# Reordering an early-fusion layer: DMA hops before weight loads, one load moved to GpSimd, splits and sums in another order

## What was changed

Six things move; the arithmetic stays, and only three copies' engines and the places in the lists differ. SyncE's `up_load`s stand behind the hop of tile 21 and are spread among later hops. `lora_A` is loaded by GpSimd, `lora_B` too, of which 15 of 16 matrices earlier; two of the four rearranging copies of `lora_A` go to VectorE and ScalarE. VectorE's `sums`, `refine` and `lo_tile1` change places. In the opening ScalarE's statistics are cut in three, and TensorE's mask sums stand behind products.

```diff
             def up_load(s):
-                if s < NTXT - 1:
-                    sp.wait_ge(w1_free, 2 * s + 2)
-                else:
-                    sp.wait_ge(gemm_ok, T1)
+                sp.wait_ge(gemm_ok, T1)
...
-                if g == T1 - 1:
-                    for i in range(2):
-                        sp.wait_ge(up_out[i], 64)
-                    sp.wait_ge(bi_out, 32)
-                    up_load(0)
-                    up_load(1)
                 store_mid(g - 1)
...
             nat2(T1 + 3)
-            up_load(2)
+            for i in range(2):
+                sp.wait_ge(up_out[i], 64)
+            sp.wait_ge(bi_out, 32)
+            up_load(0)
             store_mid(T1 - 1)
             hop(T1 + 2)
             nat2(T1 + 4)
+            up_load(1)
             hop(T1 + 3)
             nat2(T1 + 5)
-            up_load(3)
             hop(T1 + 4)
+            up_load(2)
             store_out(T1)
...
+                if g == T1 + 2:
+                    up_load(3)
# GpSimd
             for q in range(NQ):
                 if q % QB:
                     other_factors(q)
+                if q == NQ - 3:
+                    pool.wait_ge(wave_ok, NM)
+                    pool.dma_start(bl_nat[:, 0:NLORA - 1, :, :],
+                                   lora_B[0:NLORA - 1].rearrange("n (p c) r -> p n c r", c=OPB)).then_inc(lb_in, 16)
+            pool.wait_ge(r_ok, NQ)
+            pool.wait_ge(l_ok, NQ)
+            pool.dma_start(a_nat[:, :, :], lora_A.rearrange("n (r q) i -> (n r) q i", q=NQR)).then_inc(la_in, 16)
+            pool.dma_start(bl_nat[:, NLORA - 1, :, :], lora_B[NLORA - 1].rearrange("(p c) r -> p c r", c=OPB)).then_inc(lb_in, 16)
...
-            for q in range(NQR):
-                if q == NQR - 1:
-                    pool.wait_ge(aperm_ok, 1)
-                G.tensor_copy(a_perm[q], a_nat[:, q, :].rearrange("p (k j) -> p j k", j=KC)).then_inc(aperm_ok, 1)
+            for q in (0, NQR - 1):
+                ins = G.tensor_copy(a_perm[q], a_nat[:, q, :].rearrange("p (k j) -> p j k", j=KC))
...
# ScalarE: opening; `stats` is now mean + spread + root
             hi_weight(1)
+            mean(0)
+            hi_tile1(1)
             center(3)
-            hi_tile1(1)
+            spread(0)
             modes_out(0, 4, 0)
             hi_weight(2)
+            mean(1)
             center(4)
             hi_weight(3)
-            stats(0)
+            spread(1)
...
             center(7)
-            stats(1)
+            root(0)
+            root(1)
# ScalarE, tiles from 2 on
-                if g == T1 - 5:
-                    low_rank_loads()
...
+                if g == T1 - 5:
+                    act.wait_ge(la_in, 16)
+                    S.activation(a_perm[2], a_nat[:, 2, :].rearrange("p (k j) -> p j k", j=KC), ACT.Copy).then_inc(aperm_ok, 1)
                 if g < T1 - 2:
                     stats(g)
# VectorE
                 elif g == 3:
                     refine(g - 1)
-                    factors(1)
+                    build(1)
+                    raw_turns(TURNS[g])
                     lo_tile1(4)
-                    sums(1)
-                    raw_turns(TURNS[g])
                     turns(TURNS[g])
                     build(2)
...
                     elif len(blocks) == 2:
+                        if blocks[0] % QB == 1:
+                            refine(g - 1)
                         build(blocks[0])
-                        refine(g - 1)
-                        factors(blocks[1])
+                        if blocks[0] % QB != 1:
+                            refine(g - 1)
                         lo_tile1(g + 1)
-                        sums(blocks[1])
+                        build(blocks[1])
                     else:
+                        if blocks[0] % QB == 1:
+                            refine(g - 1)
                         build(blocks[0])
-                        refine(g - 1)
+                        if blocks[0] % QB != 1:
+                            refine(g - 1)
...
                     lo_tile1(g + 1)
+                    dve.wait_ge(la_in, 16)
+                    V.tensor_copy(a_perm[1], a_nat[:, 1, :].rearrange("p (k j) -> p j k", j=KC)).then_inc(aperm_ok, 1)
# TensorE
             weight_tile(3)
-            block_sums(6)
             pe.wait_ge(k_ev, 1)
             quarter(1, 0)
+            block_sums(6)
             weight_tile(4)
+            quarter(0, 1)
             block_sums(7)
-            quarter(0, 1)
...
-                        if k == KC - 1:
+                        if k == (KC - 3 if g == 3 else KC - 1):
                             for q in TAPS.get(g, ())[1:]:
                                 tap_products(q)
```

More of the change, by code:

```diff
@@ L216, in build_fusion_layer @@
         tr_ok, hi_ok, lo_ok = sem("tr_ok"), sem("hi_ok"), sem("lo_ok")
-        w1_free = sem("w1_free")
         gemm_ok, main_ok, acc_free = sem("gemm_ok"), sem("main_ok"), sem("acc_free")
@@ L627, in _ @@
             pool.wait_ge(la_in, 16)
-            for q in range(NQR):
-                if q == NQR - 1:
-                    pool.wait_ge(aperm_ok, 1)
-                G.tensor_copy(a_perm[q], a_nat[:, q, :].rearrange("p (k j) -> p j k", j=KC)).then_inc(aperm_ok, 1)
-            pool.wait_ge(lb_in, 16)
+            for q in (0, NQR - 1):
+                ins = G.tensor_copy(a_perm[q], a_nat[:, q, :].rearrange("p (k j) -> p j k", j=KC))
+                if q == 0:
+                    then(ins)
+                else:
+                    ins.then_inc(aperm_ok, 1)
+            pool.wait_ge(lb_in, 32)
             for c in range(OPB):
@@ L692, in hi_tile2, with mean @@
                 S.activation(d_hi[t % 2][:, :, :], dT[:, :, :], ACT.Copy).then_inc(hi_ok, 1)
-            def stats(t):
+            def mean(t):
                 f = t % 8
@@ L702, in stats, with spread, root @@
                 then(S.activation(rest[:, :], h_t[BUF[t]][:, :], ACT.Copy, scale=-1.0 / D, accum_out=sc[:, f, 0:1]))
+            def spread(t):
+                f = t % 8
+                rest = d_t[0] if t < T1 + 2 else spare
                 then(S.activation(rest[:, :], h_t[BUF[t]][:, :], ACT.Square, bias=sc[:, f, 0:1], accum_out=sc[:, f, 1:2]))
+            def root(t):
+                f = t % 8
                 S.activation(sc[:, f, 2:3], sc[:, f, 1:2], ACT.Sqrt, bias=half_pi[:, 2:3], scale=1.0 / D)\
                  .then_inc(st_ok[t // T1], 1)
+            def stats(t):
+                mean(t)
+                spread(t)
+                root(t)
             def normal(t):
@@ L790, in _ @@
             waves(0, first=False)
[L792 to L796, removed]
             def shared_hi():
@@ L1477, in a_gating @@
                     pe.wait_ge(g8_ok, 1)
-                    pe.wait_ge(aperm_ok, NQR)
+                    pe.wait_ge(aperm_ok, NQR - 1)
                     pe.wait_ge(bslo_ok, 2)
@@ L1525, in _ @@
                         ins.then_inc(gemm_ok, 1)
-                    elif g == T1 - 1:
-                        ins.then_inc(w1_free, 1)
                     if g <= T1 - 5:
```

## What the kernel has to compute

```python
h = _L0_tok_ref(log_dt, x, B, inv_A_real, A_imag, 1024)      # 128 rows of taps for each of 16 channels
#   K = 2 * einsum('chn,hnl->chl', Cc, exp(dtA * ell)).real  # H=128, N=64, L=1024
h = concatenate([h, txt], axis=1)                            # (16, 160, 1024)
h = h + einsum('bsk,nk->bsn', layernorm(h), weight * elem_mask)
h = h + ffn(layernorm(h))
# ffn(x): x @ kernel + bias
#   A_eff = einsum('bn,nri->bri', gate, lora_A)    # 16 LoRAs of rank 32, gated per batch
#   B_eff = einsum('bn,nor->bor', gate, lora_B)
#   + B_eff (A_eff x) + lora_B_shared (lora_A_shared x)
```

## Where the time went without the edit

| | |
|---|---|
| median of three runs | 610.27 us (609.41 to 613.34) |
| the profiled execution | 608.87 us, span 606.8 us |
| TensorE matmul (PE) busy | 565.9 us, 93% |
| VectorE (DVE) busy | 397.7 us, 66% |
| ScalarE (ACT) busy | 300.9 us, 50% |
| GpSimd (POOL) busy | 79.0 us, 13% |
| chain that ended last | PE 67%, DVE 23%, issue 4%, DMA 3%, ACT 2% |

### Its profile

How to read it: one execution, slowest core, us unless ns; L and a number is a source line. 1 busy time by engine, 2 the same in 40 slices (tenths; PEclk the granted TensorE clock), 3 DMA queues, 4 the chain that set the end, 5 groups by cost and what they waited for, 6 DMA issues and landing times.

```text
span 606.8 us, 8471 instructions
## 1 busy us (share of the span) xinstructions
PE 565.9 (93%) x3270; PEld 492.3 (81%) x3270; DVE 397.7 (66%) x617; ACT 300.9 (50%) x511; POOL 79.0 (13%) x139
## 2 busy tenths in 40 slices
PE   2699998898999998998999979999999999999996
PEld 2699787777888786886974769999999999999995
DVE  6875979999799999635257866455545554555422
ACT  2788327736834843254567874445434543454010
POOL 5881012021002103107100000000000000000000
PEclk9889999999999999998999989999999999999999
DMA  8750123333533317199714798544445334542301
GB/s 314 289 168 2 70 70 104 105 104 105 173 105 116 127 57 212 45 327 325 256 65 125 179 261 198 134 120 117 121 136 167 115 105 133 163 122 70 100 39 70
DMA packets 52661, 85.17 MB, mean 140 GB/s; under 512 B 5147, under 2 KB 38299, under 8 KB 52494
## 3 DMA queue, kind: packets, MB, share of 16 engines
q1 hardware_dynamic: 50414, 80.44, 43.5%
q10 hardware_dynamic: 2208, 4.19, 1.8%
HBM read 42.67 MB, written 31.47 MB: 122 GB/s over the span
## 4 chain that ended last, share of the span: by engine, by line
PE 67%; DVE 23%; issue 4%; DMA 3%; ACT 2%; SPq 1%; DVEq 0%; ACTq 0%
PE acc L1389 16%; PE acc L1391 16%; PE acc L1390 16%; DVE rtmp L1091 3%; PE tp L1389 3%; PE tp L1390 3%; PE tp L1391 3%; DVE d_lo L986 3%; DVE right L1091 2%; PE side L1414 2%; DVE right L1112 2%; DVE left L1115 2%; DVE h_t L1040 2%; DMA m_nat<-in_L_attn_mask_dram 1%; PE tp L1366 1%
## 5 line engine op out<-in xcount | busy, mean ns | idle before, releaser
L1389 PE MATMUL acc<-w_hi,d_hi 128*128 128x512 f32 (+3 forms) x672 | 250.2, 372 | 12.5 <-DVE d_lo L986 8.8
L1391 PE MATMUL acc<-w_hi,d_lo 128*128 128x512 f32 (+3 forms) x672 | 242.9, 361 | 0.0
L1390 PE MATMUL acc<-w_lo,d_hi 128*128 128x512 f32 (+3 forms) x672 | 242.4, 361 | 0.0
L1389 PEld LDWEIGHTS acc<-w_hi,d_hi 128*128 128x128 f32 x672 | 127.7, 190 | 31.9 <-DVE d_lo L986 11.5
L1391 PEld LDWEIGHTS acc<-w_hi,d_lo 128*128 128x128 f32 x672 | 127.6, 190 | 19.0
L1390 PEld LDWEIGHTS acc<-w_lo,d_hi 128*128 128x128 f32 x672 | 127.9, 190 | 9.8
L754 ACT ACTIVATE kst<-side 128x512 f32<-128x512 f32 x32 | 19.1, 597 | 69.1 <-PE side L1414 68.9
L1009 DVE STREAM_TRANSPOSE dT<-q_t 128x1024 f32<-128x1024 f32 x20 | 45.6, 2279 | 5.1 <-DMA q_t<-d_t 4.5
L615 POOL TENSOR_TENSOR ltmp<-c_im,lead 128x1024 f32<-128x1024 f32 x12 | 26.1, 2175 | 171.6 <-DVE left L1115 171.6
L1391 PE MATMUL tp<-w_hi,d_lo 128*128 128x256 f32 x160 | 45.1, 282 | 0.0
L1389 PE MATMUL tp<-w_hi,d_hi 128*128 128x256 f32 x160 | 45.1, 282 | 0.0
(11 more groups left out here) (196 smaller groups left out, 853.0 us busy)
## 6 DMA issues: line engine op xcount, KB each, us to landing
q_t<-d_t SPq DMA_DIRECT2D x80, 128.0 KB, 3.4
out_dram<-h_t SPq DMA_DIRECT2D x19, 512.0 KB, 3.8
taps<-kst SPq DMA_DIRECT2D x16, 512.0 KB, 4.2
h_t<-taps SPq DMA_DIRECT2D x16, 512.0 KB, 3.3
mid_x<-h_t SPq DMA_DIRECT2D x16, 512.0 KB, 5.0
h_t<-mid_x SPq DMA_DIRECT2D x16, 512.0 KB, 4.8
m_nat<-in_L_attn_mask_dram SPq DMA_DIRECT2D x8, 512.0 KB, 7.3
w_nat<-in_L_attn_weight_dram SPq DMA_DIRECT2D x8, 512.0 KB, 5.7
```

The source lines that it names most:

```text
L1389: mm(dst, l_hi, r_hi, start=start, stop=False)
L1390: mm(dst, l_hi, r_lo, start=False, stop=False)
L1391: return mm(dst, l_lo, r_hi, start=False, stop=stop)
```

## On the chip

The changed kernel takes 589.12 us (median of 4 runs, 588.42 to 589.73), the kernel before 610.07 us beside it. One of the later executions of the kernel before, which were taken beside the experiments, took 1133.71 us, a slow run that no ratio here uses.

The account below looks back on a forecast made before the run. TensorE, busy 93% of its span, was taken to bound the kernel, leaving only idle and low-clock time to win. Junction 4, LoRA 4, tables 4 and opening 1.5 sum to 13.5 us: 610.3 to 596.8, predicted 597 us (590 to 604).

Parts of the forecast that it names:

- the chance of 0.87: Whole kernel: the chance given to a result faster by over 1%, against 0.10 within 1% and 0.03 slower.
- the tables: From 90 to 150 us, VectorE nearly full: moved sums and earlier splits let TensorE start sooner, 4 us.
- Reordering takes no work off VectorE: Table building: VectorE's work stays, so only 4 us is won, the rest of 8.8 us d_lo waits returning as sum waits.
- The opening: Start of the kernel: of 12.6 us waiting for mask sums, 8.3 is the first load; two later waits give 1.5 us.
- The junction: Passage to the second stage: up loads behind tile 21's hop recover most of TensorE's 3.7 us wait and 1.6 us clock loss, 4 us.
- The LoRA term: LoRA gating: earlier load and copies on three engines remove TensorE's 2.9 us wait for lora_A and 1.5 us clock loss, 4 us.
- The feared way to a slower kernel: LoRA gating: lora_A lands late from GpSimd's queue, ScalarE and VectorE hold back two tiles' work; 5 us lost, about 615 us.

## Looking back

### Why the prediction was too small

The direction was right and the chance of 0.87 for it too; 597 us (590 to 604) was forecast and 589.12 measured. A gain of 13.5 us was summed up from four places; it was 20.95. Two terms held and two were far too small.

**The main cause of the outcome is the order of the work on VectorE while it builds the tables: about half of the gain.** With that order put back, and with it the place of one block's products on TensorE, the changed kernel takes 599.70 us instead of 589.12, 10.6 us more; in the traces of before and after the stage is 9.2 us shorter. The forecast gave it 4 us: sums moved into VectorE's wait ahead of tile 4 and splits put ahead of factors would let TensorE start sooner, "Reordering takes no work off VectorE", and the rest would come back as waits for sums. The moves were the right ones; the step that failed is this sizing, in two ways.

First, nothing came back. TensorE's waits from block 0's products to the shared LoRA's transposes fell from 10.6 to 2.6 us, with no wait for sums among them, and 2.2 us of them (for taps loaded back, and for one block's products) the forecast had not counted at all.

Second, reordering did take busy time off VectorE, which the forecast had read as full from 14.90 in 15 us. Part of that busy time was no work. GpSimd's product of SBUF operands, released by the same sum that lets VectorE go on, ran beside VectorE's products of SBUF operands, and three of 16 of these took 2.98 us instead of 1.22. With the residual update put between them the mean fell from 1549 to 1218 ns and VectorE's total from 397.7 to 392.9 us, with a copy more to do; with this one place undone, exactly three took 2.98 us again, and VectorE was busy 3.4 us more. This is the smaller of the two ways: it is worth about 1.7 us of the kernel.

Three pieces make up the stage:
- Filling VectorE's wait of 3.30 us in tile 3 with sums and turns: about 3.6 us. Undone alone the kernel took 593.61 us. A turn product that GpSimd held up there is about 0.5 us of it: with the old opening put back it was held up too, in the new order, and the stage was only that much longer.
- The residual update ahead of blocks 5, 9 and 13: about 1.7 us. Undone alone it took 591.49 us.
- The split of the next tile ahead of the second block's products in the tiles with two blocks: between 3 and 4 us. It wasn't run alone; 3.9 us is what the other two leave of 9.2, and two waits of TensorE for the split, 0.78 and 2.48 us, are gone there.

**The opening was mis-sized: 1.5 us forecast, 4.1 us in the trace, 3.5 us over all profiles.** With it undone the kernel took 594.16 us, 5.0 us more. The forecast took less than half of two waits for mask sums (0.95 and 2.56 us). With the new lists of ScalarE and TensorE both were gone whole: with the old ones put back they measured 1.46 and 2.56 us, against a single wait of 0.55 us for a weight's split in the new, which is 3.5 of the 4.1 us. The gain then stayed to the end, through a stage in which VectorE is nearly full.

**The junction was right: 4 us forecast, 3.9 us in the trace.** With the up loads ahead of the hop again the kernel took 593.48 us, and TensorE waited 3.4 us for the low weight again. The wait fell from 3.7 to 0.3 us, which is 3.5 us. A new wait of 0.62 us took some of it back, for rows that VectorE turns behind the next tile's hop, which stands behind up loads and lands late, as it did before. So about 1 us came from the clock, and 1.4 us by the run, where the forecast named 1.6.

**The LoRA term was near: 4 us forecast, 3.0 us in the trace,** of which 1.4 us is TensorE's shorter wait and the rest the clock. With the loads and copies undone the kernel took 591.97 us; the gating itself cost 1.1 us there, and the clock didn't fall. The copies were ready in time, as forecast, but TensorE then waited 1.4 us for the split of the shared LoRA. ScalarE was late with its part: a store of taps took 10.74 us on the chain beside the loads that were moved forward, and its copy of lora_A stood in its list as well.

The feared way to a slower kernel, lora_A late from GpSimd, did not come: the copies started at 251.66 us and were done by 259.08, and TensorE came to them at 264.85.

### What to carry to other kernels

A busy share near 100% on VectorE isn't always all work: compare the durations of one shape in the profile. Where a few instructions of it take over twice the usual time, look which GpSimd instruction runs beside them, and put something that reads PSUM or small columns next to GpSimd's product; here that was worth 1.7 us. Filling waits was worth more: in engines with fixed lists, the cheapest gains are waits with a known length. Move up what is ready into the wait, and send the small transfer that somebody stands waiting for ahead of the large one that is needed a tile later; then look which transfer now stands behind it.

### What was not expected of the hardware

- The hold-up between GpSimd and VectorE can fall on either side. With GpSimd's product started inside VectorE's turn products, 0.22 us behind the first, it was GpSimd that took 4.08 us instead of 1.96, and VectorE lost little; with the old opening put back, the same order and the same 0.22 us, GpSimd took 2.00 us and VectorE's turns 3.11 instead of 1.36.
- The clock's answer to waits isn't settled by their lengths. Waits of 1.58 and 1.73 us left it at 1.00 before; with the tables' order undone, 1.47 and 1.81 us at the same place brought it to 0.63 for 4 us. With the LoRA part undone, 2.5 us left it at 1.00; before, 2.85 us brought it to 0.64 from 281 to 285 us. The Trainium skill's page "TensorE: Matmul & The Clock Gate" says, in its section "Part 1: The HAM clock gate", that the same kernel can measure different numbers of matmuls at the low clock in different runs. The four executions of the changed kernel agree: their mean granted clock lay between 0.993 and 1.000. The rows above come from different programs, so they don't show it by themselves.
- In the opening, TensorE's second wait for a mask sum lay between 0.79 and 1.62 us in the eight profiles, and tile 3 started up to 1.1 us apart with the same opening (71.91 to 73.00 us). A single difference under that says little.
